# Softmax denominators by way of a small tile and DRAM, with the sums copied out of PSUM by ScalarE

**Trace summary.** One profiled execution on the slowest core, in us unless ns is written; L12 is line 12 of the kernel. 1 busy time (PEld: TensorE's weight loads), 2 busy tenths in 40 slices (PEclk: granted clock), 3 DMA queues, 4 the chain that ended last, 5 costly groups with the idle time before them and its releaser, 6 DMA issues.

```text
span 1565.0 us, 29369 instructions; the slowest of 8 cores (1552.0 to 1565.0 us)
## 1 busy us (share of the span) xinstructions
PE 1395.4 (89%) x9702; PEld 952.9 (61%) x9702; DVE 1108.8 (71%) x1794; ACT 1021.6 (65%) x1322; POOL 374.7 (24%) x341
## 2 busy tenths in 40 slices
PE   0489899998999999999758896999999999999998
PEld 0344344433453344433337785888898888889887
DVE  5667787787756666677676877768686777777551
ACT  2348677887778777888836479755657485665551
POOL 7210000001256655641205453101000010101001
PEclk8789999999999999999979998999999999999999
DMA  9926656756355544456633465505032140505025
GB/s 274 296 61 194 190 173 190 210 180 209 108 171 173 175 149 138 143 171 216 208 105 115 135 190 158 176 2 164 27 95 96 47 143 3 188 2 156 8 75 182
DMA packets 88371, 222.82 MB, mean 142 GB/s; under 512 B 8480, under 2 KB 37408, under 8 KB 88224
## 3 DMA queue, kind: packets, MB, share of 16 engines
q1 hardware_dynamic: 86208, 214.60, 43.5%
q0 software_dynamic: 1728, 6.29, 2.4%
q10 hardware_dynamic: 288, 0.07, 0.0%
HBM read 206.24 MB, written 20.97 MB: 145 GB/s over the span
## 4 chain that ended last, share of the span: by engine, by line
PE 61%; DVE 15%; issue 7%; DMA 6%; ACT 4%; POOL 3%; SPq 3%; DVEq 0%; POOLq 0%; ACTq 0%
PE psS L711 12%; PE psS L720 12%; PE psV L741 9%; PE psV L637 9%; PE psS L621 8%; PE psP L584 3%; PE psP L600 3%; DMA stg<-wg 2%; DVE macc L1226 1%; DVE Dt L1066 1%; DVE Dt L1072 1%; DMA stg<-wu 1%; SPq L1502 1%; POOL stg L1422 1%; DMA x2n<-x2d 1%
## 5 line engine op out<-in xcount | busy, mean ns | idle before, releaser
L930 ACT ACTIVATE PT<-psS 128x1024 bf16<-128x1024 f32 x512 | 508.0, 1025 | 147.6 <-PE psS L621 141.2
L621 PE MATMUL psS<-Qz,Kz 128*128 128x512 bf16 x1024 | 311.2, 386 | 29.2 <-ACT PT L930 21.9
L637 PE MATMUL psV<-PT,Vt 128*128 128x512 bf16 x1024 | 289.2, 385 | 18.2 <-DVE Rt L1076 17.9
L720 PE MATMUL psS<-hq,tu 128*128 128x256 bf16 x2048 | 247.7, 275 | 16.0 <-DVE gup L1269 16.0
L711 PE MATMUL psS<-hq,tg 128*128 128x256 bf16 x2048 | 248.4, 275 | 9.3 <-DVE hq L1170 9.3
L741 PE MATMUL psV<-gq,dt 128*128 128x256 bf16 x2048 | 231.3, 274 | 13.3 <-DMA dt<-td 12.6
L720 PEld LDWEIGHTS psS<-hq,tu 128*128 128x128 fp8e4 x2048 | 201.2, 98 | 42.4 <-issue 18.0
L741 PEld LDWEIGHTS psV<-gq,dt 128*128 128x128 fp8e4 x2048 | 201.1, 98 | 38.2 <-issue 14.3
L711 PEld LDWEIGHTS psS<-hq,tg 128*128 128x128 fp8e4 x2048 | 202.2, 99 | 35.3 <-issue 10.0
L621 PEld LDWEIGHTS psS<-Qz,Kz 128*128 128x128 bf16 x1024 | 92.2, 98 | 167.6 <-issue 96.5
L637 PEld LDWEIGHTS psV<-PT,Vt 128*128 128x128 bf16 x1024 | 100.3, 99 | 147.2 <-issue 34.9
(11 more groups left out here) (143 smaller groups left out, 1568.7 us busy)
## 6 DMA issues: line engine op xcount, KB each, us to landing
stg<-wg SPq DMA_DIRECT2D x64, 512.0 KB, 5.5
stg<-wu SPq DMA_DIRECT2D x64, 512.0 KB, 5.2
stg<-wd SPq DMA_DIRECT2D x64, 512.0 KB, 4.7
dt<-td SPq DMA_DIRECT2D x64, 512.0 KB, 5.1
wm<-wmodT SPq DMA_DIRECT2D x48, 512.0 KB, 12.3
xin<-x SPq DMA_DIRECT2D x16, 512.0 KB, 16.6
xr<-xT SPq DMA_DIRECT2D x32, 256.0 KB, 3.8
x2d<-xr SPq DMA_DIRECT2D x32, 256.0 KB, 2.1
```

Source lines behind the costliest of these rows:

```text
L621: ins = te.matmul(bankS(2 * b + hd), Kz[c % 2][hd][:, kt * 128:(kt + 1) * 128], Qz[g % 3][hd], start=True, stop=True)
L637: ins = te.matmul((psA, psD)[hd], Vt[c % 3][:, vo:vo + 128], PT[a % NPT][:, hd * 512:(hd + 1) * 512], start=(kt == 0), stop=(kt == 15))
L720: ins = te.matmul(bankS(2 + b)[:, o_ * 256:(o_ + 1) * 256], tu[:, w:w + 128], hq[g % 2][:, db * 256:(db + 1) * 256], start=(db == 0), stop ...
L930: se.activation(PT[s % NPT], psS[:, (s % 2) * 1024:(s % 2 + 1) * 1024], AF.Exp, scale=0.125).then_inc(act_exp, 1)
```

**Timings so far.**

| what | value |
|---|---|
| median of 3 runs | 1568.64 us (1566.04 to 1570.25) |
| profiled execution, its own time | 1566.65 us |
| span of the profiled core (slowest of 8) | 1565.0 us |
| TensorE busy | 1395.4 us (89%) |
| VectorE busy | 1108.8 us (71%) |
| ScalarE busy | 1021.6 us (65%) |
| GpSimd busy | 374.7 us (24%) |
| DMA, HBM traffic over the span | 145 GB/s |

**Reference program.**

```python
scores = jnp.einsum('bhnd,bhmd->bhnm', q, kk) * scale
A = jax.nn.softmax(scores, axis=-1)
out = jnp.einsum('bhnm,bhmd->bhnd', A, v)
...
x = x + ga * _L0_attn_ref(h, L0_attn_W_qkv)
```

**Change tried.** ScalarE copies all of psV into an SBUF tile Av after a group's last weighted sum, and TensorE's next group waits for that copy. V's layout is turned for the second head, so that both heads' sums and denominators lie on the partitions where they are used. GpSimd starts two transfers that fold the 1024 denominators into a 128x8 tile; VectorE takes the reciprocal of that tile; SyncE's queue puts it to DRAM and gets it back broadcast over 64 partitions for each head; VectorE multiplies SBUF by SBUF and adds the residual. The steps behind the last weighted sum at which each part stands are in AFTER, and in AFTER_LAST for the last four groups. Background work is held back only in steps with a divide or an add. The first stage of the second layer norm loses four empty places.

```diff
+AFTER = ((1, "den"), (6, "recip"), (7, "put"), (9, "get"), (12, "divide"), (13, "add"), (14, "store"), (19, "xr"))
+AFTER_LAST = ((1, "den"), (5, "recip"), (5, "put"), (7, "get"), (10, "divide"), (11, "add"), (11, "store"))
...
-            quiet = not rest and step > rest_end[0] + 1
+            quiet = not any(what in ("divide", "add") for what, _ in self.rest[slot])
...
-                a = ([["load"]] + [w] * (9 if g == 0 else 5) +
+                a = ([["load"]] + [w] * 5 +
...
-                    rest.append(("divide", a // 16))
+                    rest.extend((s + k, what, a // 16)
+                                for k, what in (AFTER if a // 16 < 28 else AFTER_LAST))
...
-                    pe.wait_ge(div_done, g)
+                    pe.wait_ge(av_out, g)
...
+            for a in plan.av[slot]:
+                if a % 16 == 15:
+                    act.wait_ge(pe_av, a + 1)
+                    act.wait_ge(div_done, 2 * (a // 16))
+                    se.activation(Av, psV, AF.Copy).then_inc(av_out, 1)
...
-                        "p (k h e) -> p k h e", k=2, h=2)[:, :, :, 0:64]
+                        "p (k e f) -> p k e f", k=2, f=64)[:, :, 0:4:3, :]
...
-        def finish(g):
-            dve.wait_ge(pe_av, 16 * g + 16)
-            then(ve.transpose(Dt[hi, :], psV[hi, :]))
-            wait_own()
-            then(ve.reciprocal(Dc[hi, :], Dt[hi, :].rearrange("p (j i) -> p j i", i=32)[:, :, 0]))
+        def recip(g):
+            dve.wait_ge(d_den, 32 * (g + 1))
+            if g:
+                dve.wait_ge(d_rec, 16 * g)
+            ve.reciprocal(rec8, den8).then_inc(rec_done, 1)
 
         def divide(g):
-            wait_own()
-            then(ve.transpose(Dt[hi, :].rearrange("p (j i) -> p j i", i=32),
-                              Dc[hi, :].unsqueeze(2).broadcast_to([64, 32, 32])))
-            wait_own()
-            ve.tensor_tensor(Rt[lo, :], psA[lo, :], Dt[hi, 0:512], ALU.mult)
-            ve.tensor_tensor(Rt[hi, :], psD[lo, :], Dt[hi, 512:1024],
+            dve.wait_ge(av_out, g + 1)
+            dve.wait_ge(d_rb, 32 * (g + 1))
+            ve.tensor_tensor(Rb[lo, :], Av[lo, 0:512], Rb[lo, :], ALU.mult).then_inc(div_done, 1)
+            ve.tensor_tensor(Rb[hi, :], Av[hi, 512:1024], Rb[hi, :],
                              ALU.mult).then_inc(div_done, 1)
...
+        def denominators(g):
+            pool.wait_ge(av_out, g + 1)
+            pool.wait_ge(rec_done, g)
+            ge.dma_start(out=den8[lo, :], in_=Av[64:65, 0:512]).then_inc(d_den, 16)
+            ge.dma_start(out=den8[hi, :], in_=Av[0:1, 512:1024]).then_inc(d_den, 16)
...
-            if g + 2 < 32:
+
+        def denominators(what, g):
+            if what == "put":
+                sp.wait_ge(rec_done, g + 1)
+                sy.dma_start(out=bass.AP(rec_d.tensor, g * 1024, [[8, 128], [1, 8]]),
+                             in_=rec8).then_inc(d_rec, 16)
+            elif what == "get":
+                sp.wait_ge(d_rec, 16 * (g + 1))
+                sp.wait_ge(x2_done, g)
+                for h in range(2):
+                    sy.dma_start(out=Rb[half(h), :],
+                                 in_=bass.AP(rec_d.tensor, g * 1024 + h * 512,
+                                             [[0, 64], [1, 512]])).then_inc(d_rb, 16)
+            elif what == "store":
+                store_x2(g)
+                if 28 <= g < 30:
+                    load_xr(g + 2)
+            elif what == "xr":
                 load_xr(g + 2)
```

More of the change, by code:

```diff
@@ L124, in make @@
         later = deque()
-        rest, rest_end = deque(), [-9]
+        rest = deque()
         held = [False] * 4
@@ L243, in make @@
         step, began = 0, False
-        while avs:
+        while avs or rest:
             s, slot = step, ("s", step)
@@ L256, in make @@
                 if a % 16 == 15:
-                    rest.append(("divide", a // 16))
+                    rest.extend((s + k, what, a // 16)
+                                for k, what in (AFTER if a // 16 < 28 else AFTER_LAST))
             if s < LAST:
                 run(slot, st["due"] / max(1, 11 - kt))
-            if rest:
-                what, g = rest.popleft()
+            for when, what, g in [e for e in rest if e[0] <= s]:
+                rest.remove((when, what, g))
                 self.rest[slot].append((what, g))
-                if what == "divide":
-                    rest.append(("add", g))
-                else:
+                if what == "add":
                     x2.add(g)
-                rest_end[0] = s
             if s >= 29 * 16 and 28 in x2 and not queue and st["cur"] is None:
@@ L276, in make @@
             step += 1
[L277 to L281, removed]
         while side:
@@ L367, in build_nc @@
     x2_d = nc.dram_tensor("x2d", [4 * NP * 128, 512], F32, kind="Internal").ap()
+    rec_d = nc.dram_tensor("recd", [32, 1024], F32, kind="Internal").ap()
     td_d = nc.dram_tensor("td", [128, 32768], FP8, kind="Internal").ap()
@@ L422, in build_nc @@
     o = 189
-    Rt = at("Rt", o, [128, 512], F32)
-    Dt = at("Dt", o + 2, [128, 1024], F32)
+    Rb = at("Rb", o, [128, 512], F32)
+    Av = at("Av", o + 2, [128, 1024], F32)
     xr = [at("xr%d" % i, o + 6 + 2 * i, [128, 512], F32) for i in range(2)]
@@ L428, in build_nc @@
     tdo = [at("tdo%d" % i, o + 14 + i, [128, 1024], FP8) for i in range(2)]
-    Dc = at("Dc", o + 16, [128, 32], F32)
+    den8 = at("den8", o + 16, [128, 8], F32)
+    rec8 = at("rec8", o + 16 + 1 / 32, [128, 8], F32)
     o = 67
@@ L495, in build_nc @@
     d_xo = [sem("d_xo%d" % i) for i in range(3)]
+    d_den, d_rec, d_rb = sem("d_den"), sem("d_rec"), sem("d_rb")
     d_out = [sem("d_out%d" % i) for i in range(3)]
@@ L504, in build_nc @@
     act_sq, act_exp, act_cast, act_root = sem("act_sq"), sem("act_exp"), sem("act_cast"), sem("act_root")
+    av_out = sem("av_out")
     act_silu, act_abs, act_off, act_gq = sem("act_silu"), sem("act_abs"), sem("act_off"), sem("act_gq")
@@ L511, in build_nc @@
     km_done, div_done, x2_done = sem("km_done"), sem("div_done"), sem("x2_done")
+    rec_done = sem("rec_done")
     sum_done, scale_done = sem("sum_done"), sem("scale_done")
@@ L731, in down @@
                 if n < 2:
-                    pe.wait_ge(div_done, 32)
+                    pe.wait_ge(av_out, 32)
                 else:
@@ L1081, in add_residual @@
             c = g // 4
-            dve.wait_ge(div_done, g + 1)
+            dve.wait_ge(div_done, 2 * g + 2)
             dve.wait_ge(d_xr[b], 16 * (g // 2 + 1))
             dve.wait_ge(gav_done, 1)
-            ve.scalar_tensor_tensor(xr[b], Rt, gav[:, c:c + 1], xr[b], ALU.mult,
+            ve.scalar_tensor_tensor(xr[b], Rb, gav[:, c:c + 1], xr[b], ALU.mult,
                                     ALU.add).then_inc(x2_done, 1)
@@ L1342, in vector_program @@
                 taken_out(("g", s))
-            for a in plan.av[slot]:
-                if a % 16 == 15:
-                    finish(a // 16)
             taken_out(slot)
             for what, g in plan.rest[slot]:
-                (divide if what == "divide" else add_residual)(g)
+                if what == "recip":
+                    recip(g)
+                elif what == "divide":
+                    divide(g)
+                elif what == "add":
+                    add_residual(g)
             for g, stage in plan.ln[slot]:
@@ L1351, in vector_program @@
             background(slot)
-        for what, g in plan.rest[("end",)]:
-            (divide if what == "divide" else add_residual)(g)
         for g, stage in plan.ln[("end",)]:
@@ L1477, in gpsimd_program @@
             shift_rows(slot)
+            for what, g in plan.rest[slot]:
+                if what == "den":
+                    denominators(g)
             for g, stage in plan.ln[slot]:
@@ L1612, in sync_program @@
             for what, g in plan.rest[slot]:
-                if what == "add":
-                    store_x2(g)
+                denominators(what, g)
             between(slot)
-        for what, g in plan.rest[("end",)]:
-            if what == "add":
-                store_x2(g)
         between(("end",))
```

**Predicted.** TensorE was taken as the limit in attention. Terms: -17.9 (division wait) - 3 (evictions) + 6 (ScalarE's copy) + 4 (the end) = -11 us, giving 1558 us, range 1543 to 1575.

**Outcome.** The edit cost 2.4% of the run time.

The changed kernel takes 1608.7 us (median, lowest run 1605.39) against 1569.45 us for the kernel before: ratio 1.0245, 95% interval 1.0226 to 1.0265. It is slower by some 39 us.

The account below looks back on a forecast made before the run.

Parts of the forecast that it names:

- run beside the stream and have slots of slack, except at the end: Denominators' transfers in attention: claimed to be off the path with slack, so no cost was counted except at attention's end.
- each landing for 2.1 us: End of attention: the chain of recip, put, get, divide, add and store was priced with three landings of about 2.1 us.
- The wait for VectorE's division goes, -17.9 us: Attention: a group's first weighted sum no longer waits for VectorE to divide previous sums out of PSUM; up to 17.9 us saved.
- evictions come a little sooner, -3: Attention: VectorE loses two transposes of about 1.25 us a group, freeing Q and K evictions sooner; 3 us saved.
- ScalarE's copy costs 6 us: Attention: an added ScalarE pass of about 1.02 us, 32 times; 0.2 us a group of new waiting for exponentials, 6 us in all.
- The end costs 4 us: From attention into the FFN: VectorE's first FFN product 6 us later, TensorE losing about 4 us, having two gate/up pairs meanwhile.
- 6 more were forecast: FFN start: VectorE's first product, waiting for the last x2 store, was estimated 6 us later.
- the norm of the first FFN tokens was said to start later at no cost: First FFN group's norm: starts later but no longer carries the last division; no change in the 8.79 us wait.
- The way to the other side: Strongest slower case: late transfers hold VectorE 2 us a group, half reaching TensorE through late evictions; 1590 us; slower-by-over-0.3% chance 0.17.
- The transfers land late, and VectorE stands in order: Within the slower case: transfers land late behind weight loads, and VectorE stands at recip and divide for 2 us a group.

**Why the prediction was wrong.**

It forecast 1558 us, faster by 11; the kernel takes 1608.7 us.

**The main cause is the lateness of the denominators' detour through SBUF transfers and DRAM.** With the detour's latency taken out (a constant fetched right after the copy in place of the reciprocals, sums left undivided) and the copy, the products, their steps and those of the background work kept, the kernel took 1553.4 and 1554.3 us, some 55 us less than the changed kernel and some 12 us less than the one before. The prediction said that the transfers "run beside the stream and have slots of slack, except at the end". That is the step that failed. The plan gives 12 steps from copy to division; groups took 21.3 us for 16 steps before the change (595.7 us from the first exponential to group 28, divided by 28), so 12 steps are about 16 us, and without the latency they took 16.8 us in the median and at most 19.3. With it they took 18.6 us in the median and up to 26.6 us; the products end some 2 us later, and the next copy, due after those 21.3 us, needs them done.

The prediction took each landing for 2.1 us, that of a 256 KB store. The 2 KB transfers that GpSimd begins took 3.8 us in the median, the 4 KB put 4.1 us and the get 3.5 us. In the median of groups 0 to 27 the chain went so: 1.6 us from the copy's start to GpSimd's first issue, 6.7 to the reciprocal, 0.3 to the put's issue, 4.4 to the get's (nearly all of it the put's landing) and 5.3 to the division; the three landings are 11.4 us of it, the rest waiting in the order of queues and engines. The store's figure was no measure for the others because of what else is under way: with no load of 512 KB or more in flight when it is issued the put landed in 1.4 us, with two in 4.4, with three in 5.6 (medians of all cores), and 222 of the 256 puts met at least one, while in the kernel before 28 of the profiled core's 32 stores met none. GpSimd's transfers took 1.7 us with none in flight. The Trainium skill, "DMA: Bandwidth & Descriptors", section on the anatomy of one DMA, gives a fixed cost of about 2.0 us for a transfer begun by GpSimd, whatever its size; the trace comes near it with no such load in flight, and measures 3.8 us over all 64.

**The wait for VectorE's division goes, -17.9 us, and evictions come a little sooner, -3: right in size.** TensorE's idle time before weighted sums fell from 18.2 to 0.0 us. In the run without the detour's latency group 28 began at 685.3 us in place of 706.4, 21.1 us earlier. That is about the two terms together, though the copy's cost is in it and a profile of one program differs by up to 6.4 us from another's; how much is due to the evictions isn't shown.

**ScalarE's copy costs 6 us: right for the pass, but one wait was overlooked.** TensorE's wait for exponentials up to group 27, 12.7 us before, was 15.7 us with two copy tiles in turn and 21.0 us without the latency, so the pass itself costs some 3 to 8 us. But the change has one tile, and the copy must wait until the previous group has been divided out of it. That wait was in the diff and wasn't priced: 29.3 us of ScalarE up to group 27, and TensorE's wait for exponentials there 44.6 us in place of 12.7. So the changed kernel reached group 28 7.2 us late and not early. Removing this wait alone, with the two tiles, helped by a few us at most (1598.6 to 1601.7 us in three executions, 1619.6 in a fourth): the same late division then held up the end of attention longer (ScalarE's first cast of the norm stood 19.70 us in place of 10.57).

**The end costs 4 us: mis-sized.** From group 28 to VectorE's first product of the FFN it took 34.8 us more than before (139.9 against 105.1 us); without the detour's latency still 18.3 us more. So about half of it is the lateness, and the other half stays with the rest of the change, where x2 of these groups comes some ten steps later by the plan; the prediction held that nearly free. VectorE's first product came 17.5 us after TensorE's first FFN matmul, where it had come 3.7 us after it and 6 more were forecast; TensorE stood 8.9 us for it. And the norm of the first FFN tokens was said to start later at no cost. TensorE's last wait for it did fall (8.79 to 4.79 us), but ScalarE's first cast stood 10.57 us for its load with exponentials queued behind it, and TensorE 12.04 us with them. The detour in the last four groups alone, with the groups before divided by VectorE out of PSUM, cost 0.97% (1584.56 us). Dividing only the last group so (1604.92 us), or only group 28 (1604.4 and 1608.6 us), gave nothing clear of the noise; all four together, with the norm's four empty places put back, gave 14 us (1594.17 us).

**The way to the other side was named but priced too low, in odds and in size (1590 us), and it took another road.** "The transfers land late, and VectorE stands in order": it did, 55.3 us in 17 groups up to group 27. But late evictions cost TensorE 1.5 us there; the lateness reached it over ScalarE's copy and the end of attention.

**The new steps of the background work had no term in the sum; they are not the main cause.** Put into the kernel before, without the detour, these steps cost 0.99% (1584.38 us) and made the stretch from group 28 to the FFN's first product 9.0 us longer; TensorE's wait for the norm's maximum rose with them from 7.7 to 12.3 us, and is 11.4 us in the changed kernel (medians of the cores). Yet with the detour in groups 0 to 27 and the last four divided out of PSUM, the old steps were slower (ratio 1.0226) than the new ones (1.0158), and the run without the latency kept the new steps and was faster than before. What makes this interplay wasn't followed further. Nor is it settled how the detour's cost is shared among its three hops and the two queues.

**What to carry to other kernels.**

A chain over several engines and transfers is off the path only if its measured time, waits in the queues included, stays below the time after which its buffer is wanted again; price each hop by the landings of transfers that meet the same loads in flight, and read every new wait in the diff, on the copy's side too. Where the loop ends, such a chain is serial: price the last rounds apart, from the first consumer backwards. And when a wait is removed and the time stays, look for the next consumer of the same late result.

**What the runs showed of the hardware.**

A small transfer's landing depends on what else is in flight more than on its size. In the changed kernel, over all cores, with none, one, two or three loads of 512 KB or more issued before it and not yet landed, the 4 KB put landed in 1.4, 2.9, 4.4 and 5.6 us and GpSimd's 2 KB transfer in 1.7, 3.2, 4.0 and 4.5 us; the 256 KB store on the put's queue took 2.1, 2.1, 2.7 and 3.5 us (medians).

VectorE is slowed where it works in SBUF beside GpSimd. Before, the product out of PSUM took 681 to 685 ns in all 64 cases; out of SBUF it takes 690 ns in the median and up to 1674 ns. GpSimd was at work beside each of the 24 products that took over 800 ns, and beside 4 of the other 40. The norm's affine passes show it too: before, GpSimd had ended its work when the first eight ran; now its own passes of the norm and its quantizing run beside them. Timeline of the kernel before, then of the changed kernel:

```profile
786.00 2.66 DVE L1118 TENSOR_SCALAR x2n<-x2n,bvec,modv 128x256 f32<-128x256 f32 x8
```

```profile
802.49 4.05 DVE L1121 TENSOR_SCALAR x2n<-x2n,bvec,modv 128x256 f32<-128x256 f32 x4 [1.30 <-POOL x2n L1416]
```

Four passes took 4.05 us where eight took 2.66. The Trainium skill, "SBUF — State Buffer", section on the two separate sides of SBUF, says that VectorE and GpSimd share a port pair that one of them holds for a whole instruction, which concerns VectorE's operations with two inputs in SBUF and some others; these rows agree.

A long stand also costs TensorE its clock. In the changed kernel it stood 11.84 us for the norm's maximum; right after it, from 826.7 to 830.5 us, the granted clock was 0.50 (1.2 GHz) and a pair of score matmuls took 1.06 us, and from 830.6 us it was 1.00 (2.4 GHz) and 0.59 us:

```profile
827.23 1.06 PE L621 MATMUL psS<-Qz,Kz 128*128 128x512 bf16 x2
...
830.60 0.59 PE L621 MATMUL psS<-Qz,Kz 128*128 128x512 bf16 x2
```

The kernel before shows the same behind its stand of 6.69 us: from 797.2 to 802.4 us the granted clock was 0.50 and such a pair took 1.06 us.
